# Three running scans over 512 columns issued as six over 256, in the rounds of a graph attention kernel

## What was changed

Each of the three scans is issued as two scans of 256 columns. The second half starts from the last column of the first half, so a drain stands between them. The two sums are interleaved: first half of `z`, first half of `u`, drain, second half of `z` (which now raises `z_ready`), second half of `u`.

```diff
--- before.py
+++ after.py
@@ -16,6 +16,7 @@
 E = 25000
 TILES = 4
 CHUNK = TILES * P
+HALF = CHUNK // 2
 EDGE_CHUNKS = 50
 NODE_CHUNKS = 98
 NP = NODE_CHUNKS * CHUNK
@@ -679,8 +680,12 @@
 
                 def max_before(c, m):
                     k = m % 2
-                    v.tensor_tensor_scan(mg[k][:, :], att[k][:, 0:CHUNK], w["run_gap"][:, bass.ds(c * CHUNK, CHUNK)],
-                                         mg[1 - k][:, CHUNK - 1:CHUNK], ALU.max, ALU.add)
+                    for h, before in ((0, mg[1 - k][:, CHUNK - 1:CHUNK]), (1, mg[k][:, HALF - 1:HALF])):
+                        v.tensor_tensor_scan(tile(mg[k], h, HALF), att[k][:, h * HALF:(h + 1) * HALF],
+                                             w["run_gap"][:, bass.ds(c * CHUNK + h * HALF, HALF)], before,
+                                             ALU.max, ALU.add)
+                        if h == 0:
+                            v.drain()
 
                 def above_max(c, m):
                     k = m % 2
@@ -699,15 +704,18 @@
                     v.scalar_tensor_tensor(t["ve"][:, :], t["ps_v"][:, :], w["bqkv"][:, 2:3],
                                            d[m % 2][:, CHUNK:2 * CHUNK], ALU.add, ALU.mult).then_inc(t["v_used"], 1)
 
-                def sum_e(c, m):
+                def sums(c, m):
                     k = m % 2
-                    v.tensor_tensor_scan(z[k][:, :], d[k][:, 0:CHUNK], d[k][:, CHUNK:2 * CHUNK],
-                                         z[1 - k][:, CHUNK - 1:CHUNK], ALU.mult, ALU.add).then_inc(t["z_ready"], 1)
-
-                def sum_ve(c, m):
-                    k = m % 2
-                    v.tensor_tensor_scan(u[k][:, :], d[k][:, 0:CHUNK], t["ve"][:, :],
-                                         u[1 - k][:, CHUNK - 1:CHUNK], ALU.mult, ALU.add)
+                    for h, at in ((0, slice(CHUNK - 1, CHUNK)), (1, slice(HALF - 1, HALF))):
+                        same, e = (d[k][:, h * HALF + i:h * HALF + i + HALF] for i in (0, CHUNK))
+                        z_sum = v.tensor_tensor_scan(tile(z[k], h, HALF), same, e, z[k if h else 1 - k][:, at],
+                                                     ALU.mult, ALU.add)
+                        if h == 1:
+                            z_sum.then_inc(t["z_ready"], 1)
+                        v.tensor_tensor_scan(tile(u[k], h, HALF), same, tile(t["ve"], h, HALF),
+                                             u[k if h else 1 - k][:, at], ALU.mult, ALU.add)
+                        if h == 0:
+                            v.drain()
 
                 def softmax_out(c, m):
                     v.wait_ge(t["rz_ready"], base + c + 1)
@@ -727,7 +735,7 @@
 
                 stages = [
                 (1, spread_2), (None, v.drain), (1, moments_2), (2, arguments), (0, spread_1), (2, weigh_v),
-                (None, v.drain), (3, norm_3), (2, sum_e), (2, sum_ve), (0, moments_1), (None, v.drain),
+                (None, v.drain), (3, norm_3), (2, sums), (0, moments_1), (None, v.drain),
                 (1, normed_s), (2, softmax_out), (0, scale_s), (0, weigh), (1, products), (None, v.drain),
                 (1, max_before), (4, new_rows), (0, add_bias), (None, v.drain), (1, above_max)]
                 if rnd == ROUNDS - 1:
```

## What the kernel has to compute

```python
for _ in range(DEPTH):                       # 3 rounds
    x = _ln(h, norm_w, norm_b)
    q, k, v = split(_ln(x, nin_w, nin_b) @ Wqkv)
    att = q[src] * k[dst] * scale
    mx = segment_max(att, dst)
    e = exp(att - mx[dst])
    z = segment_sum(e, dst)
    rst = segment_sum(v[src] * e / z[dst], dst)
    h = h + gelu(_ln(rst, no_w, no_b) @ W1 + b1) @ W2 + b2
```

## Baseline

| what | value |
|---|---|
| time, median of 3 runs | 5368.78 us (5360.58 to 5375.47) |
| profiled execution | 5368.24 us, span 5366.4 us |
| busy over the span | DVE 4535.7 us (85%), PE 3993.8 (74%), POOL 3969.7 (74%), ACT 3680.4 (69%) |
| rounds: first and last write of new rows by DVE | 703.9 us and 3299.6 us |

### One profiled run, no edit

The page is one execution under the profiler, slowest core; times in us unless marked ns, Lnnn a source line. Parts: engine busy times, 40 slices in busy tenths (PEclk is TensorE's granted clock), DMA queues, the critical chain, the costliest instruction groups (busy, mean ns, idle before and its releaser), DMA issues. The chain is left out here.

```text
span 5366.4 us, 68899 instructions
## 1 busy us (share of the span) xinstructions
PE 3993.8 (74%) x13484; PEld 2104.5 (39%) x13484; DVE 4535.7 (85%) x14999; ACT 3680.4 (69%) x7316; POOL 3969.7 (74%) x3508
## 2 busy tenths in 40 slices
PE   1111298989969998987999997776777688878887
PEld 1111143434424444433443443444444355545554
DVE  6999898888868898978999996988887799977665
ACT  2333398888868898886898996766766588863222
POOL 5889767777657777756777775777777676767777
PEclk6555599999989999998999997878778799989888
DMA  7999611111111111111122222444444466652222
GB/s 236 337 340 345 224 34 41 40 43 44 41 31 37 41 43 45 43 34 44 52 57 60 60 60 71 145 163 165 155 166 152 156 196 198 207 152 60 64 66 53
DMA packets 257628, 603.75 MB, mean 113 GB/s; under 512 B 73951, under 2 KB 79551, under 8 KB 257317
## 3 DMA queue, kind: packets, MB, share of 16 engines
q1 hardware_dynamic: 148516, 402.73, 21.4%
q0 software_dynamic: 108800, 198.28, 14.2%
HBM read 288.90 MB, written 336.59 MB: 117 GB/s over the span
## 5 line engine op out<-in xcount | busy, mean ns | idle before, releaser
L594 POOL DMA_INDIRECT rounds_hd<-h_table,all_dst_idx x600 | 668.9, 1115 | 182.9 <-issue 181.6
L594 POOL DMA_INDIRECT rounds_hs<-h_table,all_src_idx x600 | 643.6, 1073 | 193.9 <-issue 181.9
L908 PE MATMUL rounds_ps_hid<-rounds_n,all_w 128*128 128x512 f32 x1200 | 628.8, 628 | 23.9 <-ACT rounds_hid L820 19.7
L604 POOL DMA_INDIRECT h_table<-rounds_new,all_end_idx x400 | 422.7, 1057 | 246.8 <-DVE rounds_new L726 130.0
L918 PE MATMUL rounds_ps_y<-rounds_hid,all_w 128*128 128x512 f32 x1200 | 568.6, 597 | 0.0
L519 PE MATMUL start_ps_cnt<-all_ones_row,start_count 1*128 1x1 f32 x400 | 93.1, 350 | 483.5 <-DVE start_count L477 483.5
L407 POOL DMA_INDIRECT start_gx<-in_x,all_dst_idx x200 | 352.2, 1761 | 99.3 <-issue 51.2
L820 ACT ACTIVATE rounds_hid<-rounds_ps_hid,all_b 128x512 f32<-128x512 f32 x600 | 395.0, 686 | 32.8 <-PE rounds_ps_hid L908 32.7
L918 PEld LDWEIGHTS rounds_ps_y<-rounds_hid,all_w 128*128 128x128 f32 x1200 | 221.0, 190 | 308.6 <-issue 289.3
L604 POOL DMA_INDIRECT x_table<-rounds_new,all_end_idx x200 | 214.4, 1072 | 115.9 <-issue 60.0
L908 PEld LDWEIGHTS rounds_ps_hid<-rounds_n,all_w 128*128 128x128 f32 x1200 | 212.9, 199 | 220.7 <-issue 127.4
(11 more groups left out here) (292 smaller groups left out, 13055.7 us busy)
## 6 DMA issues: line engine op xcount, KB each, us to landing
layer_xe<-edges SPq DMA_DIRECT2D x100, 256.0 KB, 4.4
start_x<-in_x SPq DMA_DIRECT2D x49, 512.0 KB, 5.5
h_table<-start_h SPq DMA_DIRECT2D x49, 512.0 KB, 6.5
h_table<-start_a SPq DMA_DIRECT2D x49, 512.0 KB, 5.1
h_table<-start_b SPq DMA_DIRECT2D x49, 512.0 KB, 6.1
x_table<-start_q SPq DMA_DIRECT2D x49, 512.0 KB, 3.7
x_table<-start_p SPq DMA_DIRECT2D x49, 512.0 KB, 4.5
gat_x<-x_table SPq DMA_DIRECT2D x49, 512.0 KB, 5.0
```

The lines of the kernel that those rows point to most:

```text
L594: pool.indirect_dma_start(out=tile(rows, j), out_offset=None, in_=tabs[rnd][:, :], in_offset=AX(ap=tile(idx, c * TILES + j, 1), axis=0)).t ...
L604: pool.indirect_dma_start(out=tabs[rnd + 1][:, :], out_offset=AX(ap=tile(w["end_idx"], c * TILES + j, 1), axis=0), in_=tile(new[k], j), in ...
L908: pe.matmul(ps_hid[j % 2][:, :], tile(w["w1"], j), n3[m % 2][:, :], start=True, stop=True)\
```

## On the chip

New time over old: 1.0046, so close to no change.

The changed kernel takes 5392.95 us (median of 5 runs, 5389.62 to 5395.03) against 5368.78 us: a ratio of 1.0046, 95% interval 1.0031 to 1.0060. It is slower, by 24 us where 61 were forecast, and lies just inside the lower end of the forecast range, 5390 us. The profiled execution's span grew from 5366.4 to 5391.8 us.

A forecast was written before the change was run, and what follows sets the result against it. GpSimd and VectorE were both taken to set the pace. VectorE's added 0.7 to 0.8 us a chunk, less 0.33 hidden, left about 0.4 x 150 chunks = 60 us: 5430 us predicted, range 5390 to 5490, slower 0.80.

The forecast's parts named there:

- What VectorE pays: In each chunk's scans, three more fixed costs (about 0.3 us) and two drains with lost overlap (about 0.4) cost VectorE 0.7 us.
- a later inverse of z: At the sums' end, z ends only one half scan before u, so its inverse starts relatively later; may add 0.1 us.
- What is hidden: In each chunk, VectorE's 0.33 us of waiting for gathered rows hides about that much, leaving about 0.4 us on the path.
- The way to the other side that the forecast named: GpSimd's transfers run shorter beside half scans and GpSimd keeps the pace: not slower, about 5365 us; faster 0.07, same 0.13.

## Looking back

### Why the forecast was right in direction and wrong in size

VectorE's loop does six chunks per turn; an ordinary chunk, below, is one in which no turn falls. Gathers and scatters are the indirect transfers that GpSimd issues, eight and four per chunk.

- **What VectorE pays: right.** The forecast added three fixed costs and two drains to 0.7 us a chunk, and perhaps 0.1 for a later inverse of z. The timeline shows 0.78 us: the three half-scan pairs take 0.40 us more for the sums and 0.38 us for the maximum. The wait for the inverse did not grow (in round 1 its total went from 4.3 to 3.0 us).
- **What is hidden: the step that failed.** The forecast read 0.33 us of waiting for gathers per chunk in one stretch of 300 us in round 2, took that for all that VectorE could hide, and so left 0.4 us on the path in each of 150 chunks, 60 us. Measured over the ordinary chunks, nothing is left in round 1 (16.38 to 16.37 us), 0.12 us in round 2, and 0.61 us in round 3 (16.38 to 16.99): 27.5 us over 114 chunks, 0.24 each. The wait of that one stretch was neither all the room that VectorE had nor the same in every round: over whole rounds its waits for gathers came to 24.1, 23.8 and 6.1 us, which is about 0.5, 0.5 and 0.1 us a chunk. After the change it needs 16.4 us a chunk in rounds 1 and 2, so before it needed about 16.4 - 0.78 = 15.6, an estimate, where GpSimd's pace was 16.3 to 16.4: some 0.7 us of room in two rounds. Part of it stood in the trace as waits for ScalarE, 4 to 5 us a round for each of two results. GpSimd's part of it is measured: with one scatter less per chunk the kernel before went to 15.9 us, not to 15.6, so 0.4 to 0.5 us were GpSimd's, and the rest lay elsewhere, in waits for ScalarE among others. In round 3 the room was about a seventh of a microsecond: there the kernel before went only from 16.38 to 16.25 us when GpSimd had a transfer less. The same 16.25 us came with all twelve transfers when VectorE's code lay 64 instructions later, so that this last bit was GpSimd's is not shown.
- **The main cause of the measured 24 us** is that VectorE, dearer by 0.78 us a chunk, sets the pace of every chunk after the change, but in two rounds of three it only took the place of GpSimd, which had set a pace about as slow. Shown: with one of four scatters left out, the kernel before went to 15.9 us a chunk in rounds 1 and 2 and hardly moved in round 3 (16.25), while the changed kernel kept 16.37, 16.46 and 16.99. With GpSimd so relieved the change costs 73 us (5380.22 against 5306.78). In round 3 VectorE also adds x, 0.68 us for each chunk, and had little room left. The ordinary chunks of round 3 alone give 23.3 us; rounds 1 and 2 give 4.2.
- **The way to the other side that the forecast named was real, but too small.** GpSimd's transfers did run shorter beside half scans: none over 1.44 us, where whole scans left gathers of up to 2.0 us, and the sums split alone brought rounds 1 and 2 down to 15.9 us a chunk with all twelve transfers in place, 23.5 us less over the ordinary chunks of all rounds. With both splits VectorE's own 16.4 us stood above that. The Trainium skill (SBUF — State Buffer, section "Who interferes with whom") says that a VectorE instruction with two SBUF inputs contends with a GpSimd instruction that reads SBUF. The trace of the kernel before agrees for scans alone: 195 of its 196 gathers over 1.4 us overlap one, and gathers beside a scan take 1.30 us in the mean. Beside VectorE's other instructions with two tensor inputs in SBUF they take 0.97 us, as much as beside none (0.97), and a gather inside a whole scan of u took 0.99 us; so two SBUF inputs are not enough to tell which transfer is long.
- **A term that the forecast lacked: the loading of code at the turns of VectorE's loop.** VectorE stands idle 2 to 5 us there, every six chunks, 65.9 us in the three rounds before and 55.4 after: round 1 went from two stalls a turn to one, round 3 from one to two. This belongs to where the code lies, not to the scans: 64 drains ahead of the rounds took 40 us off the kernel before (5374.84 to 5334.42) with the loops unchanged, and the two kernels with one split alone, 59 and 80 us faster than the kernel before, owe 45 and 51 us of it to the chunks with a turn, by their profiles. The Trainium skill (Runtime: NRT & Kernel Launch, section "Instruction fetch mechanics") says that a taken branch to a page outside the engine's small window must fetch it before going on. The traces agree: each such idle time has a packet of 8 KB of the code queue in it, and the three rounds without stalls (round 1 with the maximum split alone and with the sums split alone, round 3 of the kernel before with the 64 drains) moved 14 or 15 such packets each, every other round 43 to 50. How large the window is they do not show.
- **What stays open.** The kernel before varied by 8 us between its three sets of runs (medians 5368.78, 5377.22 and 5374.84), a third of the 24 us. Two placements were tried, so how much of the 24 us another placement of the changed code would keep isn't settled: with 64 drains in both, the difference was 55 us (5389.30 against 5334.42), part of it in later stages that the change doesn't touch (2072.0 against 2057.0 us). And the traces show that gathers are longer beside whole scans, not why only some are.

### What to carry to other kernels

When two engines are nearly level, price a change on one of them stage by stage: the wait that is visible in one stretch is neither all of the room there nor any measure of a stage where the same engine has an instruction more. A split that shortens long VectorE instructions can speed up GpSimd's transfers and still lose if VectorE then sets the pace; try its parts alone. Before a change of half a per cent in a looped kernel is believed, compare the idle time at the loop's turns, or shift the code by some instructions and measure again.

### Not expected of the hardware

- The place of the code was worth more than the change: 64 drains ahead of the loops, -40 us; stalls at a turn of 0, 2.3 to 3.5, or about 4.6 us in all, by placement.
- A scan of 512 columns takes 1.28 us and one of 256 takes 0.75, so (1.28 - 0.75) / 256 = 2.07 ns a column and about 0.22 us fixed; a plain product of 512 columns takes 0.69 us.
- GpSimd's instruction for a gather of 128 rows, 0.94 us at the shortest, reaches 2.0 us beside whole scans and 1.44 us beside halves; beside VectorE's other instructions with two inputs in SBUF it stays at 0.97 us in the mean.
